# Side work behind the down products, a contiguous learning operand, a shift matrix by copies and accumulating loads

### Which function is being tuned?

```python
x = x + relu(conv1x1(concat(ln_c(x), local_similarity_5x5(ln_c(x)))) + b)
t = t + sum_e combine0[:, e] * ((silu(ln(t) @ wg[e]) * (ln(t) @ wu[e])) @ wd[e])   # 16 experts, top 8, width 192
x = x + sum_e combine1[:, e] * ((gelu(n @ w1[e].T) * (n @ w3[e].T)) @ w2[e].T)     # n = ln_c(x), 8 experts, top 2, width 256
t = t + SCALE * (gelu(n @ Ws1.T + bs1) @ Ws2.T + bs2                               # n = ln(t), one shared expert, width 1024
                 + sum_e gates[:, e] * (gelu(n @ W1[e].T + b1[e]) @ W2[e].T + b2[e]))  # 8 experts, top 2
```

### What does the change do?

- PE issues the down product of step n - 2 ahead of the transposes, router products and scale transposes of step n, and in the shared steps ahead of the row transposes, the rank product and the learning. DVE does its copies of transposed rows and its reading of raw weights ahead of the product of the step; in the shared steps the row work comes ahead of the split. ACT takes the rows ahead of the shared split.
- The learning operand has the slot tile as the innermost dimension of every DVE and POOL operation; its place in memory is the same.
- The shift matrix is filled by 20 copies out of the f16 identity instead of three selects over 1600 columns. The pick matrices, the bias parts and the router weight parts are made after the last gram has been read.
- The answers of the second mixture for lots 2 to 4 are added to X by six accumulating DMA loads that POOL issues; the loads into a stage and POOL's 12 additions fall away. Lot 1 is added by DVE as before. The addition and norm of lot 2 move into the first two shared steps, and its rows start at step 2.

```diff
+SCALES1 = GLU_PIECES + 1
+GLU_SPLITS = SCALES1 + 3
+WIDE_LOOKS = GLU_SPLITS + 1 + GLU_PIECES
+SCALES2 = WIDE_LOOKS + LOOKS + 2
...
-        y_stage = R[:, FREE_Q * BLOCK + NE * BLOCK:FREE_Q * BLOCK + NE * BLOCK + 8 * CHUNK].rearrange("p (g k t c) -> p g k t c", g=LOTS, k=TOP1, t=LOT)
+        y_stage = R[:, FREE_Q * BLOCK + NE * BLOCK:FREE_Q * BLOCK + NE * BLOCK + 2 * CHUNK].rearrange("p (k t c) -> p k t c", k=TOP1, t=LOT)
...
-        learn = spare[:, 0:CHOICES * PARTS * SLOT_TILES // 2].bitcast(F16).rearrange("p (c v q) -> p v q c", v=PARTS, c=CHOICES)
+        learn = spare[:, 0:CHOICES * PARTS * SLOT_TILES // 2].bitcast(F16).rearrange("p (c v q) -> p c v q", v=PARTS, c=CHOICES)
...
-            for g, first in ((1, 1), (2, 7), (3, 14)):
+            for g, first in ((1, 2), (2, 7), (3, 14)):
...
-            for g in range(LOTS):
-                for k in range(TOP1):
-                    sp.dma_start(y_stage[:, g, k], y_d[k * TOKENS + g * WIDE:k * TOKENS + (g + 1) * WIDE].rearrange("(t p) c -> p t c", p=P)).then_inc(y_in[g], 16)
+            for k in range(TOP1):
+                sp.dma_start(y_stage[:, k], y_d[k * TOKENS:k * TOKENS + WIDE].rearrange("(t p) c -> p t c", p=P)).then_inc(y_in[0], 16)
...
+            near = ident16[:].rearrange("p (a b) -> p a b", b=COLS)
+            sel = shift[0:KEYS].rearrange("p (w q c r) -> p w q c r", w=QROWS, q=COLS, c=CS)
+            for row in range(QROWS):
+                for cc in range(CS):
+                    lo, hi = max(0, PAD - cc), min(COLS, COLS + PAD - cc)
+                    last = pool.tensor_copy(sel[:, row, lo:hi, cc, :], near[0:KEYS, row:row + CS, lo + cc - PAD:hi + cc - PAD].rearrange("p r q -> p q r"))
+            link(last)
+            pool.sem_inc(consts, 1)
+
+            pool.wait_ge(gram_out, IMAGES)
...
-            sel = shift[0:KEYS]
-            link(pool.affine_select(out=sel, in_=sel, compare_op=ALU.not_equal, fill=1.0, base=PAD,
-                                    pattern=[[-COLS, QROWS], [-1, COLS], [-1, CS], [-COLS, CS]], channel_multiplier=1))
-
-            link(pool.affine_select(out=sel, in_=sel, compare_op=ALU.is_ge, fill=0.0, base=-PAD,
-                                    pattern=[[0, QROWS], [1, COLS], [1, CS], [0, CS]], channel_multiplier=0))
-            link(pool.affine_select(out=sel, in_=sel, compare_op=ALU.is_ge, fill=0.0, base=COLS - 1 + PAD,
-                               pattern=[[0, QROWS], [-1, COLS], [-1, CS], [0, CS]], channel_multiplier=0))
-            pool.sem_inc(consts, 1)
...
-            for lo in range(LOT, TILES, 2):
-                g, half = lo // LOT, lo % LOT // 2
-                pool.wait_ge(y_in[g], 32)
-                xt = X[:, lo:lo + 2, :].rearrange("p t c -> p (t c)")
-                for k in range(TOP1):
-                    y = y_stage[:, g, k, 2 * half:2 * half + 2].rearrange("p t c -> p (t c)")
-                    pool.tensor_tensor(xt, xt, y, ALU.add).then_inc(x_pool, 1)
-                    pool.wait_ge(x_pool, lo - LOT + k + 1)
+            for b, landed in enumerate(scattered):
+                pool.wait_ge(landed, 16 * ((SLOT_TILES - b + Y_RING - 1) // Y_RING))
+            for k in range(TOP1):
+                for g in range(1, LOTS):
+                    if k:
+                        pool.wait_ge(y_in[g], 16 * k)
+                    pool.dma_start(X[:, g * LOT:(g + 1) * LOT, :], y_d[k * TOKENS + g * WIDE:k * TOKENS + (g + 1) * WIDE].rearrange("(t p) c -> p t c", p=P),
+                                   accum_op=ALU.add).then_inc(y_in[g], 16)
             pool.wait_ge(learn_hot, 1)
-            wide_q = (P, SLOT_TILES, CHOICES)
-            pool.tensor_tensor(learn[:, 0], learn[:, 2], token_no[:].unsqueeze(1).broadcast_to(wide_q), ALU.mult)
-            pool.tensor_tensor(learn[:, 1], learn[:, 2], gate2[:, 0].unsqueeze(1).broadcast_to(wide_q), ALU.mult).then_inc(learn_hot, 1)
+            wide_q = (P, CHOICES, SLOT_TILES)
+            pool.tensor_tensor(learn[:, :, 0], learn[:, :, 2], token_no[:].unsqueeze(2).broadcast_to(wide_q), ALU.mult)
+            pool.tensor_tensor(learn[:, :, 1], learn[:, :, 2], gate2[:, 0].unsqueeze(2).broadcast_to(wide_q), ALU.mult).then_inc(learn_hot, 1)
             pool.wait_ge(learn_hot, 2)
-            pool.tensor_tensor(learn[:, 2], learn[:, 2], gate2[:, 1].unsqueeze(1).broadcast_to(wide_q), ALU.mult).then_inc(learn_hot, 1)
+            pool.tensor_tensor(learn[:, :, 2], learn[:, :, 2], gate2[:, 1].unsqueeze(2).broadcast_to(wide_q), ALU.mult).then_inc(learn_hot, 1)
...
-                if 0 <= n - UNITS0 - 15 < GLU_PIECES:
-                    glu_hi(n - UNITS0 - 15)
+                if 0 <= n - UNITS0 - GLU_SPLITS < GLU_PIECES:
+                    glu_hi(n - UNITS0 - GLU_SPLITS)
...
-                shared_hi(m)
                 t = row_tile(m - 1)
                 if t is not None:
                     rows_hi(2, t)
+                shared_hi(m)
...
+                if LOT <= n < TILES:
+                    rows_home(0, n, xnT[:, n // LOT, :, :, n % LOT * P:(n % LOT + 1) * P], 6)
+                raw_side(n)
+                if g >= 0 and off in (10, 13, 16, 19):
+                    t = g * LOT + (off - 10) // 3
+                    if t >= 2:
+                        dve.wait_ge(n_lg, TILES + t - 1)
+                    rows_home(1, t, x16T[:, t % 2], 4 + 2 * (g % 2))
                 units0(n)
-                if LOT <= n + LATER - 2 < TILES:
-                    t = n + LATER - 2
-                    rows_home(0, t, xnT[:, t // LOT, :, :, t % LOT * P:(t % LOT + 1) * P], 6)
-                raw_side(n)
                 units_lo0(n)
...
+            wide_q = (P, CHOICES, SLOT_TILES)
 
             def learnings(i):
 
-                link(nc.vector.tensor_tensor(learn[:, 2], iota_t[:].unsqueeze(2).broadcast_to(wide_q),
-                                             slot_pf[:, 1].unsqueeze(1).broadcast_to(wide_q), ALU.is_equal))
-                nc.vector.tensor_tensor(learn[:, 0], learn[:, 2], token_no[:].unsqueeze(1).broadcast_to(wide_q), ALU.mult)
+                link(nc.vector.tensor_tensor(learn[:, :, 2], iota_t[:].unsqueeze(1).broadcast_to(wide_q),
+                                             slot_pf[:, 1].unsqueeze(2).broadcast_to(wide_q), ALU.is_equal))
+                nc.vector.tensor_tensor(learn[:, :, 0], learn[:, :, 2], token_no[:].unsqueeze(2).broadcast_to(wide_q), ALU.mult)
...
             def learnings_gates(i):
-                link(nc.vector.tensor_tensor(learn[:, 1], learn[:, 2], gate2[:, 0].unsqueeze(1).broadcast_to(wide_q), ALU.mult))
-                nc.vector.tensor_tensor(learn[:, 2], learn[:, 2], gate2[:, 1].unsqueeze(1).broadcast_to(wide_q), ALU.mult).then_inc(learn_ok[i], 1)
+                link(nc.vector.tensor_tensor(learn[:, :, 1], learn[:, :, 2], gate2[:, 0].unsqueeze(2).broadcast_to(wide_q), ALU.mult))
+                nc.vector.tensor_tensor(learn[:, :, 2], learn[:, :, 2], gate2[:, 1].unsqueeze(2).broadcast_to(wide_q), ALU.mult).then_inc(learn_ok[i], 1)
...
             def y_add(g, half):
 
                 lo = g * LOT + 2 * half
+                dve.wait_ge(y_in[g], 16 * TOP1)
                 if g:
-                    dve.wait_ge(x_pool, lo - LOT + 2)
                     dve.sem_inc(x3_ok, 1)
                 else:
-                    dve.wait_ge(y_in[g], 32)
                     xt = X[:, lo:lo + 2, :].rearrange("p t c -> p (t c)")
-                    y0, y1 = (y_stage[:, g, k, 2 * half:2 * half + 2].rearrange("p t c -> p (t c)") for k in range(TOP1))
+                    y0, y1 = (y_stage[:, k, 2 * half:2 * half + 2].rearrange("p t c -> p (t c)") for k in range(TOP1))
...
-            y_add(1, 0)
-            y_add(1, 1)
-            norm_lot(1, 1, LN_EPS, normed_ok[1])
             for m in range(SHARED_STEPS):
+                t = row_tile(m)
+                if t is not None:
+                    rows_of(2, t)
+                t = row_tile(m - 1)
+                if t is not None:
+                    rows_lo(2, t)
+                shared_lo(m)
                 for q in late_pieces(m - 1):
                     late_lo(q)
-                shared_lo(m)
+                if m == 0:
+                    y_add(1, 0)
+                    y_add(1, 1)
+                if m < 2:
+                    norm_lot(1, 1, LN_EPS, normed_ok[1], ((0, 1), (2, 3))[m])
...
-                t = row_tile(m)
-                if t is not None:
-                    rows_of(2, t)
-                t = row_tile(m - 1)
-                if t is not None:
-                    rows_lo(2, t)
...
+                if n in (18, 19, 20):
+                    comb_T0(n - 17)
+                down(n - 2)
                 if LOT <= n + LATER - 2 < TILES:
                     rows_T0(n + LATER - 2)
                 if LOT <= n + LATER - 3 < TILES:
                     logits0(n + LATER - 3)
-                if n in (18, 19, 20):
-                    comb_T0(n - 17)
                 lot, off = n // UNITS0 - 1, n % UNITS0
```

(69 more changed lines are left out.)

### What did one profiled run look like?

The page is one execution under the profiler, slowest core; times in us unless marked ns, Lnnn a source line. Parts: engine busy times, 40 slices in busy tenths (PEclk is TensorE's granted clock), DMA queues, the critical chain, the costliest instruction groups (busy, mean ns, idle before and its releaser), DMA issues.

```text
span 1209.1 us, 19897 instructions
## 1 busy us (share of the span) xinstructions
PE 978.0 (81%) x6829; PEld 625.7 (52%) x6829; DVE 715.9 (59%) x1322; ACT 463.4 (38%) x688; POOL 399.7 (33%) x324
## 2 busy tenths in 40 slices
PE   0689479899999999997068883678827999999996
PEld 0545246555566565554035551345514776777764
DVE  7846568749578667765857675645694333332332
ACT  0121366533454333333037772536613332333321
POOL 8600033333233233322037773300052333334332
PEclk9955589999999999999569997789868999999998
DMA  8400031146466676530216646013203122222221
GB/s 279 128 0 1 0 89 56 59 141 195 125 192 190 188 204 196 183 117 19 79 48 204 216 158 202 29 40 105 92 18 96 29 43 37 44 37 37 43 32 22
DMA packets 65596, 120.09 MB, mean 99 GB/s; under 512 B 10163, under 2 KB 35944, under 8 KB 65507
## 3 DMA queue, kind: packets, MB, share of 16 engines
q1 hardware_dynamic: 54275, 98.40, 26.7%
q0 software_dynamic: 11232, 20.46, 7.6%
HBM read 101.91 MB, written 16.91 MB: 98 GB/s over the span
## 4 chain that ended last, share of the span: by engine, by line
PE 37%; issue 26%; DVE 15%; POOL 13%; DMA 4%; ACT 3%; SPq 0%; POOLq 0%; DVEq 0%; ACTq 0%
POOL h L639 10%; PE ps L1673 8%; PE ps L1674 7%; PE ps L1675 7%; PE ps L1668 4%; POOL hT L646 2%; DVE R L1450 2%; PE ps L1736 1%; PE ps L2101 1%; DVE hT L1550 1%; POOL answers_by_choice L660 1%; DVE R L1052 1%; PE ps L1965 1%; PE ps L2054 1%; PE ps L2056 1%
## 5 line engine op out<-in xcount | busy, mean ns | idle before, releaser
L639 POOL TENSOR_TENSOR h<-h,R 128x512 f32<-128x512 f32 x96 | 132.1, 1376 | 379.9 <-ACT h L787 274.4
L1673 PE MATMUL ps<-R 128*128 128x512 f16 (+1 forms) x448 | 157.5, 363 | 16.4 <-DVE R L1221 9.8
L1674 PE MATMUL ps<-R 128*128 128x512 f16 (+1 forms) x448 | 157.2, 362 | 0.0
L1675 PE MATMUL ps<-R 128*128 128x512 f16 (+1 forms) x448 | 157.0, 362 | 0.0
L793 ACT ACTIVATE hT<-h 128x512 f16<-128x512 f32 x96 | 60.4, 629 | 186.7 <-DVE h L1250 157.0
L1250 DVE TENSOR_TENSOR h<-ps,h 128x512 f32<-128x512 f32 x96 | 66.1, 688 | 104.1 <-POOL h L639 103.6
L690 POOL DMA_INDIRECT out_tokens<-ybuf,token x39 | 61.9, 1586 | 165.4 <-DVE ybuf L1648 162.5
L977 ACT ACTIVATE h<-ps,unscale 128x1024 f32<-128x1024 f32 x39 | 43.5, 1115 | 182.6 <-PE ps L1675 182.6
L1673 PE MATMUL ps<-R,hT 128*128 x390 | 106.4, 273 | 2.8 <-DVE h L1506 1.1
L1861 PE MATMUL ps<-R,hT 128*128 128x256 f16 x384 | 105.5, 275 | 3.4 <-DVEq L1160 1.6
L1674 PE MATMUL ps<-R,hT 128*128 x390 | 106.3, 273 | 0.0
(11 more groups left out here) (329 smaller groups left out, 2142.4 us busy)
## 6 DMA issues: line engine op xcount, KB each, us to landing
R<-weights_by_expert SPq DMA_DIRECT2D x192, 128.0 KB, 3.0
spare<-in_w SPq DMA_DIRECT2D x44, 512.0 KB, 3.9
R<-in_w SPq DMA_DIRECT2D x44, 512.0 KB, 4.0
R<-in_wgu SPq DMA_DIRECT2D x32, 192.0 KB, 6.3
R<-answers_by_choice SPq DMA_DIRECT2D x8, 512.0 KB, 7.6
R<-in_wd SPq DMA_DIRECT2D x8, 384.0 KB, 6.4
X<-in_x SPq DMA_DIRECT2D x4, 512.0 KB, 5.7
R<-in_w2c SPq DMA_DIRECT2D x4, 512.0 KB, 4.4
```

Of the source, the lines that this page charges most:

```text
L639: pool.tensor_tensor(s_gate[:, b], s_gate[:, b], combs[:, n % RING], ALU.mult).then_inc(m_comb, 1)
L1673: nc.tensor.matmul(out, a_hi, w_hi, start=start, stop=False)
L1674: nc.tensor.matmul(out, a_hi, w_lo, start=False, stop=False)
L1675: return nc.tensor.matmul(out, a_lo, w_hi, start=False, stop=stop)
```

### How long did it take before?

| | |
|---|---|
| median of 3 runs | 1212.94 us (1210.72 to 1214.14) |
| the profiled execution | 1210.89 us, span 1209.1 us |
| PE busy | 978.0 us (81%) |
| DVE busy | 715.9 us (59%) |
| ACT busy | 463.4 us (38%) |
| POOL busy | 399.7 us (33%) |
| 0 to 60 us | PE 19.40, DVE 51.23, POOL 45.91 us busy |
| 60 to 120 us | PE 53.32, DVE 32.24, POOL 0.00 us busy, granted clock 0.53 |
| 250 to 350 us | PE 95.76, DVE 64.87, POOL 32.23 us busy |
| 540 to 616 us | PE 32.73, DVE 56.61, POOL 8.53 us busy |
| 860 to 925 us | PE 34.30, DVE 52.70, POOL 23.76 us busy |

### Faster or slower?

Run time went down by 4.5%.

The changed kernel takes 1157.99 us (median of 4 runs, 1157.12 to 1158.62) and the kernel before, run beside it, 1211.83 us. The ratio is 0.9554 (95% interval 0.9535 to 0.9572), so the kernel is 53.8 us faster. The profiled execution has a span of 1155.4 us; PE was busy for 969.1 us of it, DVE 665.3, ACT 460.0 and POOL 367.6. PE lost 9 us of work and the span 53.7 us, so most of the gain is time that PE no longer waits. DVE's busy time fell by 50.6 us, and part of that shortens the run directly: in the first learning the others wait for DVE's products.

A forecast was written before the change was run, and what follows sets the result against it. The prediction held that the bound differs by stage, DVE limiting the start, and priced each place by itself: 16 + 17 + 13 + 3 + 3 = 52 us, from 1213 to 1161 us, between 1145 and 1183 us.

The forecast's parts named there:

- The start: Image stage: with POOL down to short copies, DVE's row operations no longer wait, images done near 38 us; 16 us gained.
- The first learning: Serial stretch after the dense loop: four DVE products fall from 5.6 to 1.4 us each when contiguous; 17 us gained.
- The second learning: Learning in the shared steps: PE, idle 21.00 us until POOL's last product, starts 13 us earlier with shorter products.
- The accumulating loads: Around the second mixture's answers: loads take 17.34 us of adds off POOL but share DMA engines with lot 1's; 3 us gained.
- The shared steps: Shared expert's loop: down products ahead of side work fill PE's waits; 1 us gained.
- The rival: Shared steps, from a follow-up run: POOL's twelve gone additions and the loads made the rest of the gain; no chance given.
- The dense loop: First loop, 96 steps, PE 95% busy: down products ahead of side work fill PE's waits; 2 us gained.
- The way to the other side: Whole kernel: slow loads stall DVE over 30 us, first-loop steps lengthen 0.3 us, start's gain lost; 1222 us; slower 0.03.

### Why was the prediction right in sum and wrong in some of its steps?

The time forecast was 1161 us and 1158 us was measured. The forecast direction and size of the whole hold. But its terms do not all hold. Two misses of over 20 us each, one either way, cancelled, and that the sum came out within 3 us is luck.

**The main cause of the measured gain.** The span fell by 53.7 us: 74.1 us won in four places, 20.0 us lost in one, and 0.4 us lost in small differences. Won: 23.0 us before the first silu, by taking POOL's long operations out of DVE's way; 16.2 us in the first learning and 8.2 us behind the 25th shared gelu, by contiguous products; 26.7 us in the first 24 shared steps, by the order of the work, which costs some 4.5 us behind them. Put back one at a time, the strided operand cost 26.7 us and the order of the shared steps on three engines 21.9 us. Lost: 20.0 us in the 96 dense steps, by the new place of DVE's work; with that alone put back the kernel took 1133.0 us, 25.0 us less.

**The start, forecast 16 us, measured 23.0.** The mechanism was right: DVE's row operations waited while POOL worked. Two of them on one image took 0.73 to 0.74 us with POOL quiet, and 3.66 us beside two POOL operations of 2.6 us each. The term was too small for two reasons. DVE's short operations ahead of the images had waited as well (one of 16 elements took 4.70 us before and 0.18 us after), so the images began at 14.15 instead of 20.78 us and ended at 34.0 us, not at the forecast 38. And the setup beside the convolution tiles, for which 3 us were taken off, cost nothing: the images ended 23.0 us sooner and the first silu came 23.0 us sooner. With POOL's setup run at once, beside the images, the first silu came 8.4 us later and the kernel took 1164.8 us. The Trainium skill's page "SBUF — State Buffer", section "SBUF: two separate sides", says of the port pair that the two engines share: "The shared pair is an **exclusive lock**, not a bandwidth split". The traces agree: the row operations stretched to whole operations of POOL, while the operation that reads PSUM kept its 0.68 us.

**The first learning, forecast 17 us, measured 16.2.** Right by the forecast mechanism. Each DVE product went from 5.60 to 1.46 us, and back to 5.60 with the strides put back.

**The second learning, forecast 13 us, measured 8.2.** The mechanism was right, and what the prediction left out is a cost of the new order in the shared steps. The wait of PE did fall by 14.5 us, from 21.00 to 6.52; POOL's three products took 2.7, 3.3 and 3.1 us, where 2.6 us each had been estimated. But 6.3 us were given back round it: PE reached the wait 3.3 us later after the 25th shared gelu than before (14.5 against 11.2 us), the learning's own matmuls took 0.5 us more, and from their end to the last mixture it took 26.6 instead of 24.1 us, a stretch in which the chain of waits ran through loads of the last weights in both kernels (twice, 3.7 us each, after; once, 4.7 us, before). With the old order of the shared steps on all three engines and the contiguous operand kept, the first and the last of these were as before, 11.1 and 24.2 us, and the whole stretch took 49.4 us, 12.7 us less than before: near the forecast 13 us. With the strides put back, 10.8 us were lost here.

**The accumulating loads, forecast 3 us, measured none.** DVE's small norm operations did get their short time (a copy of 4 elements from 1.25 to 0.17 us), and the first row operation began 5.4 us after the first addition instead of 7.3. But the stores of the rows, now among the last three accumulating loads, held ACT up by 3.19 and 1.43 us where it had been 0.47 and 0.46, as the timeline of ACT in the changed kernel shows:

```profile
739.17 0.42 ACT L762 ACTIVATE ybuf<-spare 128x256 f16<-128x256 f32 x1 [3.19 <-DMA normed_rows<-ybuf]
...
741.50 0.42 ACT L762 ACTIVATE ybuf<-spare 128x256 f16<-128x256 f32 x1 [1.43 <-DMA normed_rows<-ybuf]
```

So the first shared gelu came 32.7 us after the last gelu of the second mixture, against 32.3. That the loads held the stores up is read from their times alone. The loads were not put back in a run of their own, and what they are worth by themselves, in this stretch and in the shared steps where POOL's additions are gone, stays open.

**The shared steps, forecast 1 us, measured 26.7.** This step failed in size. The prediction took the loops to be near PE's limit, which was true of the dense one (PE busy 95.76 us of 100) and was not read for the shared one. There PE was busy for 60.07 of the 75 us from 785 to 860, and steps took up to 7.6 us. They were a ring through three engines: DVE split, normed and made rows, PE transposed them and only then did the down product, and ACT's next high part waited for that product. In the kernel before, ACT waited 41.4 us in these 24 steps for the down product, after the change 7.6 us. The rows ahead of the split, and the down product ahead of the transposes, open the ring. With all three engines' order put back the 24 steps took 104.5 us instead of 75.0; with PE's alone 80.8 us. So DVE's and ACT's new order is by itself worth 23.7 of those 29.5 us; PE's by itself was not run. The rival, that the gone additions of POOL made this gain, falls: they stayed gone in that run. Net of the 4.5 us that it costs in the stretch behind, the new order is worth 25.0 us of these two stretches.

**The dense loop, forecast 2 us faster, measured 20.0 us slower.** This is the step that was wrong in its sign. The prediction saw PE's side of the new order (a down product no longer behind a wait) and treated DVE's as neutral: it had raised 0.3 us a step only as the unlikely other side, and 0.21 us a step came. PE's side was right: with PE's old order put back, the loop took 10 us more. DVE's was not neutral. In each step DVE makes a product, ACT its high part, and DVE then the low part. Before, DVE did the copy of transposed rows and the reading of raw weights between its product and its low part, while ACT made the high part. Ahead of the product, they lengthen DVE's own ring and leave the wait for ACT empty: DVE waited there in all 96 steps, 78.4 us together, against 37 steps and 24.3 us before. And in the first lot (the first 24 steps) the copy is the link that lets PE transpose the next tile, which lets ACT make its rows, which stand ahead of ACT's high part: one ring of 5.65 us where steps had taken about 4.4. With DVE's old order alone the loop took 403.5 us, against 428.6 us in the changed kernel and 408.6 us before.

**The way to the other side.** The prediction put it at 1222 us, but its own parts give more: over 30 us of waiting for the loads, 0.3 us in each of 96 steps (29 us) and the start's 16 us gone lead from 1161 to some 1236 us. Only the second came about, in part. DVE did not wait for the loads of lot 2 in the first shared step, and the start kept its gain.

### What carries over to other kernels?

In a loop where several engines hand one value round, draw the ring for each engine's order before moving anything: work that stands between an engine's hand-over and its next need of the answer costs nothing as long as it fits into the wait, and the same work ahead of the hand-over can lengthen the ring. Reordering two engines at once should be timed one engine at a time: in the dense loop PE's half was worth 5 to 10 us and DVE's half cost 25. And an operation of a few elements that takes microseconds (16 elements a partition in 4.70 us here, and in 0.18 us once POOL was out of the way) is a reason to look at what the other engines do at that moment.

### What did the runs show of the hardware that was not expected?

- A DVE product of 1248 f16 elements a partition took 5.60 us when neighbouring writes lay 234 bytes apart and 1.46 us when they were contiguous: 4.5 against 1.2 ns an element. On POOL it was 5.6 and 6.5 us from one start to the next, against 2.7 and 3.3 us. The Trainium skill's page "SBUF — State Buffer", section "Door 1: The DMA port swizzle", says that each access to a new line of 16 bytes pays a penalty; the traces agree that far strides cost, with a factor of 3.8 on DVE.
- POOL held DVE's row operations up even when it worked on 32 partitions only: two of them took 3.66 us beside two POOL operations of 2.6 us, and 0.73 us with POOL quiet.
- In the convolution stage PE was busy for 51.99 of 55 us and yet at a granted clock of 0.50, that is 1.2 GHz, after the change as before it (52.04 of 55 us at 0.50). In the images ahead of it the granted clock had been 0.96 with PE busy for 17.04 of 38 us. It is a stage of f32 products and transposes. The stage's row of the changed kernel (busy us of PE, of weight loads, of DVE, ACT and POOL, the clock, the DMA share and GB/s):

```profile
42.00:97.00 55.00, 51.99 (x120) 29.59 (x119) 32.66 (x49) 10.53 (x31) 13.71 (x21) 0.50 0.00 1
```
